# One value tile behind each first projection, linear values and gate in one product, slot information turned for two experts at once, and fewer filler matmuls

**Trace summary.** One profiled execution on the slowest core, in us unless ns is written; L12 is line 12 of the kernel. 1 busy time (PEld: TensorE's weight loads), 2 busy tenths in 40 slices (PEclk: granted clock), 3 DMA queues, 4 the chain that ended last, 5 costly groups with the idle time before them and its releaser, 6 DMA issues. The chain is left out here.

```text
span 833.6 us, 14228 instructions
## 1 busy us (share of the span) xinstructions
PE 741.5 (89%) x5317; PEld 493.5 (59%) x5317; DVE 563.2 (68%) x1275; ACT 444.4 (53%) x940; POOL 115.4 (14%) x92
## 2 busy tenths in 40 slices
PE   5898788989999999999998789999887999999992
PEld 4474443343443434342484458899635799999992
DVE  5755898897999989880096674166766656666651
ACT  0465144546777777779834269522452545565540
POOL 0300000000000000000004010000150015554553
PEclk9999569797999999999999799999997989999997
DMA  6000000000000000000011000000040135555534
GB/s 178 1 1 1 8 2 1 0 3 2 2 2 2 2 1 3 2 2 2 3 31 38 1 10 1 2 2 2 2 142 1 39 73 98 100 120 109 100 35 99
DMA packets 29142, 25.44 MB, mean 31 GB/s; under 512 B 7336, under 2 KB 26798, under 8 KB 28974
## 3 DMA queue, kind: packets, MB, share of 16 engines
q1 hardware_dynamic: 19812, 18.19, 7.9%
q0 software_dynamic: 6912, 4.72, 5.3%
q10 hardware_dynamic: 2352, 1.63, 0.7%
HBM read 18.04 MB, written 7.86 MB: 31 GB/s over the span
## 5 line engine op out<-in xcount | busy, mean ns | idle before, releaser
L880 DVE TENSOR_REDUCE pmax<-PS 128x1 f32<-128x512 f32 (+3 forms) x432 | 252.3, 651 | 30.5 <-PE PS L806 19.3
L919 ACT ACTIVATE probs<-PS 128x512 f32<-128x512 f32 x408 | 212.2, 612 | 97.9 <-PE PS L840 66.2
L806 PE MATMUL PS<-ks,qs 48*128 48x512 f32 (+2 forms) x480 | 107.0, 477 | 11.9 <-DVE pmax L880 7.2
L866 PE MATMUL PS<-probs,v 128*32 128x512 f32 (+1 forms) x960 | 115.2, 562 | 1.5 <-ACT o L922 1.4
L840 PE MATMUL PS<-qs,ks 50*128 50x512 f32 (+1 forms) x480 | 96.6, 441 | 9.8 <-DMA qs<-mT 5.2
L806 PEld LDWEIGHTS PS<-ks,qs 48*128 48x128 f32 x480 | 48.3, 205 | 94.1 <-DVE pmax L880 51.7
L1872 POOL DMA_INDIRECT row_sums<-expert_out,slot_index x48 | 77.4, 1613 | 120.7 <-DVE expert_out L1963 90.6
L361 POOL TENSOR_SCALAR xn<-h,mv,rstd 128x192 f32<-128x192 f32 x8 | 9.6, 1198 | 500.9 <-DVE rstd L390 400.5
L840 PEld LDWEIGHTS PS<-qs,ks 50*128 50x128 f32 x480 | 47.9, 200 | 48.2 <-ACT probs L919 18.3
L1910 PE MATMUL PS<-wo_parts,hid_high 128*128 128x384 f32 x240 | 70.1, 362 | 5.8 <-issue 4.8
L1970 DVE SCALAR_TENSOR_TENSOR hid_low<-PS,hid_high 128x320 fp32r<-128x320 f32 x96 | 45.1, 487 | 25.5 <-ACT hid_high L2069 24.9
(11 more groups left out here) (283 smaller groups left out, 1254.5 us busy)
## 6 DMA issues: line engine op xcount, KB each, us to landing
wo<-in_L_ffn_wo SPq DMA_DIRECT2D x8, 576.0 KB, 4.5
wi<-in_L_ffn_wi SPq DMA_DIRECT2D x8, 384.0 KB, 3.6
wi<-in_L_ffn_wi SPq DMA_DIRECT2D x16, 192.0 KB, 4.3
xn<-in_pe ACTq DMA_DIRECT2D x4, 384.0 KB, 6.1
row_sums<-h SPq DMA_DIRECT2D x2, 768.0 KB, 9.6
out<-row_sums SPq DMA_DIRECT2D x2, 768.0 KB, 5.8
qs<-mT SPq DMA_DIRECT2D x48, 4.0 KB
row_sums<-expert_out,slot_index POOLq DMA_INDIRECT x48, 3.6
```

What stands on the lines that cost most here:

```text
L806: mm = nc.tensor.matmul(k.PS[:, banks[i], at * width:(at + 1) * width], qs[rows, 2 * g + pair, qt * P:(qt + 1) * P], ks[rows, 2 * g + pair ...
L866: mm = nc.tensor.matmul(k.PS[HROW * j:HROW * (j + 1), B_PV, start:start + cols], v[:, kt, row:row + HROW], probs[n % PROBS][:, j, at:at + ...
L880: nc.vector.tensor_reduce(row[:, heads, kc], k.PS[:, bank, 0:width * len(pairs)].rearrange("p (a n) -> p a n", n=width), AX.X, ALU.max).th ...
L919: nc.scalar.activation(dst, src, ACT.Exp, scale=SCALE).then_inc(exped, 1)
```

**Starting point.**

| quantity | before |
|---|---|
| median of 3 runs | 845.76 us (843.8 to 845.88) |
| the profiled execution's own time | 835.8 us |
| its span | 833.6 us |
| mean granted TensorE clock | 0.941 of full speed |
| PE busy | 741.5 us (89%) |
| VectorE busy | 563.2 us (68%) |
| ScalarE busy | 444.4 us (53%) |
| GpSimd busy | 115.4 us (14%) |
| filler matmuls (L170) | 226, 56.1 us busy |

**Task.**

```python
h = tok(x)                                                  # S = 2048, D = 192
h = h + softmax_attn(ln(h))                                 # q, k, v = x Wq, x Wk, x Wv; causal; 12 heads
h = h + slot_ffn(ln(h))
def linear_attn(x):                                         # 4 heads of 64
    q, k, v = elu(x @ Wq) + 1, elu(x @ Wk) + 1, x @ Wv      # Wv: 192 x 256
    S, z = cumsum(k v^T), cumsum(k)
    return ((q S) / max(q . z, 1e-6)) @ Wo * sigmoid(x @ Wg)  # Wg: 192 x 192
h = h + linear_attn(ln(h))
def moe(x):                                                 # 8 experts, top 2, 80 slots per group
    gate, idx = top_k(softmax(x @ w_router), 2)
    place = position of the token in its expert's slots (cumsum of one-hot)
    expert_in = dispatch(place) x;  out = combine(gate, place) (relu(expert_in wi) wo)
h = h + moe(ln(h))
```

**Modification.** In the first projections one value tile follows each of the 16 units, where two followed each of the first eight. The linear value and gate weights lie side by side in one tile of 448 columns, so a token tile's values and gate come from one product, and ScalarE reads the bank twice, with a copy and with the sigmoid. The slot information of experts 4 to 7 is kept on partitions 32 to 41, beside that of experts 0 to 3 on partitions 0 to 9; one product with a block unit matrix turns two experts at once, into 20 columns of one bank. GpSimd clears that tile in the routing stage, between its low parts of the rows and those of the first expert's weights. The fillers after the place counts go from 12 to 3, those at the experts' start from 8 to 4.

```diff
 # first projections, TensorE (ScalarE's copies follow the same order)
             for n in range(NU):
                 project(n)
-                if n < NT // 2:
-                    project_v(2 * n)
-                    project_v(2 * n + 1)
+                project_v(n)
                 if n:
                     stack(n - 1)
...
 # linear projection
-    rest = [(what, t) for what in ("turn", "v", "gate") for t in range(NT)]
+    rest = [(what, t) for what in ("turn", "rows") for t in range(NT)]
...
-                    n, m = (DIM1, "v") if what == "v" else (D, "g")
-                    te.wait_ge(w[m].parts, 2)
-                    last = product_xw(nc, k.PS[:, bank, 0:n], w[m].high, w[m].low, slice(0, n),
+                    te.wait_ge(w["vg"].parts, 2)
+                    last = product_xw(nc, k.PS[:, bank, 0:DIM1 + D], w["vg"].high, w["vg"].low, slice(0, DIM1 + D),
                                       k.xT, k.xl, slice(t * P, (t + 1) * P))
...
-                elif what == "v":
-                    last = nc.scalar.activation(lin["v"][:, t, :, 0:D1], ps[:, 0:DIM1].rearrange("p (h d) -> p h d", d=D1), ACT.Copy)
                 else:
-                    last = nc.scalar.activation(lin["gate"][:, t, :], ps[:, 0:D], ACT.Sigmoid)
+                    nc.scalar.activation(lin["v"][:, t, :, 0:D1], ps[:, 0:DIM1].rearrange("p (h d) -> p h d", d=D1), ACT.Copy)
+                    last = nc.scalar.activation(lin["gate"][:, t, :], ps[:, DIM1:DIM1 + D], ACT.Sigmoid)
                 last.then_inc(kept, 1)
...
 # routing
             last.then_inc(made, 1)
-            k.keep_busy(12, 7)
+            k.keep_busy(3, 7)
...
+            nc.gpsimd.memset(moe["infoT"][:, :, :].bitcast(F32), 0.0).then_inc(moe["infoT_cleared"], 1)
             pool.wait_ge(moe["wi_high"], 1)
             nc.gpsimd.tensor_tensor(moe["wil"][:, 0], moe["wi"][:, :, :], moe["wih"][:, 0].bitcast(F32), ALU.subtract).then_inc(moe["wi_low"], 2)
...
 # dispatch
-                        last = nc.vector.tensor_copy(moe["infoT"][:, eh * 4:(eh + 1) * 4, at],
+                        last = nc.vector.tensor_copy(moe["infoT"][eh * INFO_AT:eh * INFO_AT + INFO, :, at],
                                                      k.PS[0:INFO, B_INFO + eh, 0:EHALF].rearrange("p (e c) -> p e c", c=CAP)[:, :, c])
...
 # experts
                 for s in range(ST):
-                    at = (e % 4 * ST + s) * INFO
-                    last = mm(k.PS[:, B_O + e // 4, at:at + INFO], moe["infoT"][:, e, TILE_AT[s] * P:(TILE_AT[s] + 1) * P], moe["unit"][:, :],
-                              start=True, stop=True)
+                    at = (e % 4 * ST + s) * 2 * INFO
+                    last = mm(k.PS[:, B_O, at:at + 2 * INFO], moe["infoT"][:, e, TILE_AT[s] * P:(TILE_AT[s] + 1) * P],
+                              moe["unit"][:, :, :].rearrange("p x m -> p (x m)"), start=True, stop=True)
                 last.then_inc(turned, 1)
 
-            k.keep_busy(8, B_O + 2)
+            k.keep_busy(4, B_O + 2)
             te.wait_ge(moe["unit_made"], 1)
             for u in range(AHEAD):
                 unit(0, u)
-                for e in range(4):
-                    turn_info(4 * u + e)
+                for e in range(2):
+                    turn_info(2 * u + e)
...
-                dve.wait_ge(turned, E)
+                dve.wait_ge(turned, E // 2)
...
 # memory
-            w = {m: Weights(nc, k, f"w1_{m}", a[f"L1_attn_W{m}"]) for m in "kqvg"}
+            w = {m: Weights(nc, k, f"w1_{m}", *(a[f"L1_attn_W{x}"] for x in m)) for m in ("k", "q", "vg")}
...
-            "infoT": k.sb("slot_infoT", [INFO, E, SLOTS], F32R),
-            "unit": k.sb("info_unit", [INFO, INFO], F32R),
+            "infoT": k.sb("slot_infoT", [INFO_AT + INFO, E // 2, SLOTS], F32R),
+            "unit": k.sb("info_unit", [INFO_AT + INFO, 2, INFO], F32R),
```

More of the change, by code:

```diff
@@ L69 @@
 C_ALL = C_SPARE + 1
-INFO = 2 + E
+INFO, INFO_AT = 2 + E, P // 4
 M_SEL, M_TURN = 0, NP
@@ L204, with __init__ @@
 class Weights:
-    def __init__(self, nc, k, name, src):
-        n = src.shape[1]
-        self.nc, self.src = nc, src
+    def __init__(self, nc, k, name, *srcs):
+        n = sum(src.shape[1] for src in srcs)
+        self.nc, self.srcs = nc, srcs
         self.raw = k.sb(name, [P, 2, n])
@@ L217, in load @@
     def load(self, eng):
-        for rows, at, where in ((slice(0, P), 0, slice(0, P)), (slice(P, D), 1, slice(0, DB)), (slice(P, D), 1, slice(DB, P))):
-            eng.dma_start(self.raw[where, at, :], self.src[rows, :]).then_inc(self.landed, 16)
+        first = 0
+        for src in self.srcs:
+            cols = slice(first, first + src.shape[1])
+            first += src.shape[1]
+            for rows, at, where in ((slice(0, P), 0, slice(0, P)), (slice(P, D), 1, slice(0, DB)), (slice(P, D), 1, slice(DB, P))):
+                eng.dma_start(self.raw[where, at, cols], src[rows, :]).then_inc(self.landed, 16)
     def split(self, pool):
-        pool.wait_ge(self.landed, 48)
+        pool.wait_ge(self.landed, 48 * len(self.srcs))
         self.nc.gpsimd.tensor_copy(self.high[:, :, :], self.raw[:, :, :]).then_inc(self.parts, 1)
@@ L710, in _ @@
                 nc.scalar.activation(parts[:, n % RING, 0, :], k.PS[:, B_QK + n % 2, :], ACT.Copy).then_inc(high, 1)
[L711 to L716, removed]
+                act.wait_ge(v_made, n + 1)
+                nc.scalar.activation(v[:, n, 0:H0 * VW].rearrange("p (h d) -> p h d", d=VW)[:, :, 0:DK0],
+                                     k.PS[:, B_V + n % 2, 0:D].rearrange("p (h d) -> p h d", d=DK0),
+                                     ACT.Copy).then_inc(v_kept, 1)
                 if n and PROJ[n - 1][0] == 0:
@@ L1710, in write_info @@
                 nc.vector.tensor_copy(info[:, :, :, 1], k.cst[:, C_PIDX:C_PIDX + 1].unsqueeze(2).to_broadcast([P, NT, 2])).then_inc(written, 1)
-                nc.vector.tensor_copy(moe["unit"][:, :], k.cst[0:INFO, C_ID:C_ID + INFO]).then_inc(moe["unit_made"], 1)
+                ident = k.cst[0:INFO_AT + INFO, C_ID:C_ID + 2 * INFO_AT].rearrange("p (x m) -> p x m", x=2)[:, :, 0:INFO]
+                nc.vector.tensor_copy(moe["unit"][:, :, :], ident).then_inc(moe["unit_made"], 1)
                 nc.vector.tensor_copy(high, gate).then_inc(written, 1)
@@ L1716, in keep_info @@
             def keep_info(g):
+                if g == 0:
+                    dve.wait_ge(moe["infoT_cleared"], 1)
                 for eh in range(2):
@@ L1976, in turned_info @@
                 def turned_info(at):
-                    x = ST * INFO + 1 if at >= 2 else ST * INFO
-                    return (k.PS[:, B_O:B_O + 2, at:at + 4 * x].rearrange("p b (e x) -> p b e x", x=x)[:, :, :, 0:ST * INFO]
-                            .rearrange("p b e (s m) -> p b e s m", m=INFO)[:, :, :, :, 0])
+                    x = ST * 2 * INFO + 1 if at >= 2 else ST * 2 * INFO
+                    return (k.PS[:, B_O, at:at + 4 * x].rearrange("p (e x) -> p e x", x=x)[:, :, 0:ST * 2 * INFO]
+                            .rearrange("p e (s b m) -> p b e s m", b=2, m=INFO)[:, :, :, :, 0])
                 def by_bank(x):
@@ L2164, in program @@
             "place": k.sb("moe_place", [P, NT, E]),
-            "infoT": k.sb("slot_infoT", [INFO, E, SLOTS], F32R),
-            "unit": k.sb("info_unit", [INFO, INFO], F32R),
+            "infoT": k.sb("slot_infoT", [INFO_AT + INFO, E // 2, SLOTS], F32R),
+            "unit": k.sb("info_unit", [INFO_AT + INFO, 2, INFO], F32R),
+            "infoT_cleared": k.sem("slot_infoT_cleared"),
             "unit_made": k.sem("info_unit_made"),
```

**Forecast.** TensorE was taken to end last in most of the four places changed. Savings of 2.2 + 2.7 + 0.6 + 1.5 + 0.8 = 7.8 us gave 838.0 us, between 833.5 and 843.0.

**Outcome.** Change in run time: -1.4%.

| quantity | before | after |
|---|---|---|
| median | 844.78 us (843.67 to 845.88, 4 runs) | 834.50 us (828.88 to 834.94, 4 runs) |
| ratio to before | | 0.9858, 95% interval 0.9821 to 0.9894 |
| span of the profiled execution | 833.6 us | 826.8 us |
| mean granted TensorE clock in it | 0.941 | 0.948 |
| filler matmuls (L170) | 226 | 213 |

The kernel is 10.3 us faster by the medians and 12 us by the ratio (0.0142 x 844.78); the forecast was 7.8 us, to 838.0, between 833.5 and 843.0. The two profiled executions differ by only 6.8 us.

The account below looks back on a forecast made before the run.

Parts of the forecast that it names:

- First projections: Query, key and value projections: moved value tiles partly fill TensorE's own wait in the late half; net 0.8 us saved.
- Turning: Slot information's turning at the experts: forty products become twenty, saving half the lower end of 4 to 8 us, 2.2 us.
- Routing: Fillers after the place counts: three instead of twelve end before VectorE does, saving 2.7 us.
- slower case: GpSimd's memset in routing stretches VectorE's scalar_tensor_tensor 3 us, lower clock costs 4, late projections 3: 849 us; chance of slower 0.04.
- Expert fillers: Fillers at the experts' start: dropping four of them should give 0.6 us.
- Linear projection: Value and gate in one product: 1.05 us instead of 1.16 per token tile, 1.5 us saved after one later ScalarE store.

**Why the direction was right and the forecast gain too small.**

The kernel got 10.3 us faster by the medians (12 us by the ratio, which is 832.8 us and below the forecast range of 833.5 to 843.0); the forecast was 7.8. The two largest causes are the turning of the slot information, 3.2 us of matmul time in the first pair of traces and 3.6 us when it alone was undone, and the TensorE clock in the first projections, which in the kernel before (two value tiles behind each of the first eight units) falls to half in some executions and costs 8.8 us there (the stage took 45.3 us in one trace of that kernel and 54.1 in another), 2.4 to 2.6 us on the average of many executions. Behind them come the linear projection, 1.7 us, the slot mixture, 0.6 to 2.1 us, and routing, 0.4 to 1.2 us; dispatch gave 0.6 us back. Together this makes 7.7 to 10.6 us, and what is left of the measured gain is not assigned. That the forecast came within a few microseconds is in part luck: it had turning and first projections 2.6 to 3.2 us too low and the slot mixture at nothing, and routing with the expert fillers 2.1 to 2.9 us too high.

**First projections: the step that failed.** The forecast was 0.8 us saved, because the moved value products would fill part of TensorE's waits. It took from the chain of waits that closes the run that TensorE ends last in most of the four places; that chain begins at 661.91 us, with the expert stage, and says nothing of the other three. At equal clock the stage became 1.3 us longer (46.6 against 45.3 us): the early half ended 1.3 us sooner, nearly all of it won before its first stack product, and the late half took 2.7 us more. Between stack products the four banks that query and key share set the pace of the early half: a query and key pair went only from 6.54 to 6.47 us, though two value products of 0.55 us had left it, and ScalarE's wait for the stack grew from 0.64 to 1.36 us. The forecast had said as much, that a pair shortens by less than the products taken out cost. In the late half TensorE had no wait to fill: a pair went from 4.03 to 5.11 us, the whole price of two value products.

What the forecast left out is the clock, which was at full speed in this stage in the one trace of the kernel before that it was read from. In a second trace of the same kernel TensorE waited 0.77 and 1.51 us at the passage between the halves, the granted clock fell to half at about 70.4 us, and the late half ran at 0.51. With one value tile behind each unit these waits are 0.23 and 0.95 us, and the stage took 46.6 us in all four traces that have the new order. The waits are the cause, and not the place of the value products: with the old order kept and nine fillers put into the two waits, the stage took 45.3 us, and the kernel became 2.4 us faster by the ratio (0.9971, 0.9944 to 0.9998) and 2.9 by the medians. The new order alone gave 2.6 us by the medians (ratio 0.9958, 0.9923 to 0.9993), and putting the old one back into the changed kernel cost 4.4 us in four runs.

How often the clock falls can be read from the granted clock of every execution, its mean over the span. With the old order and no fillers in the waits it is 0.921 to 0.929 in 15 of 36 executions (in 10 of 31 without the five slowest, of 849.2 us and more) and 0.932 or more in the others; with the new order or the fillers it is 0.934 or more in all 36. Of the eight executions with a trace, the two with a low mean are the two with the long stage. In the kernel before, the executions with a low mean came 6.5 us later on average in one set of 13 runs and 7.0 in another of 17; 11 of these 30 are low, so the fall costs some 2.5 us of the average, an estimate from these numbers. That an execution without a trace lost its clock at this place is inferred from its mean. Why the clock falls in one execution and stays in another with the same waits is open.

The Trainium skill, "TensorE: Matmul & The Clock Gate", section "What's actually happening", says that the throttled state is the default, that activity releases it, and that the monitoring does not start anew with the kernel, so that the moment of a change varies from run to run. The traces agree that the same code need not behave alike, 45.3 and 54.1 us; that this is the reason no run shows. The release does not show here: at half clock TensorE counts as busy for 16.00 of the 16 us from 70 to 86 us, and the clock stays at 0.51.

**Turning: right mechanism, term too small.** Halving the products was forecast at 2.2 us, half of the lower end of 4 to 8 us, which were read from a rounded 1% of the chain. The working does not give this: half of 4 is 2.0, and a rounded 1% of 833.6 us can be anything from 4.2 to 12.5 us. In that chain, read in order of time, the forty products stand with 2.32 and 3.33 us, of which half is 2.8. They took 5.79 us and the twenty 2.56, so 3.2 us went: a product of 20 columns costs 0.13 us and one of 10 costs 0.12, so half the products is about half the time, and the second half had partly run at 1.2 GHz. In the second trace of the kernel before, where more ran at half clock, the stretch to the first output product was 18.9 us, 5.4 more than after.

**Routing: one term right, given back by another.** Cutting twelve fillers to three took VectorE's wait for the block's end from 3.10 to 0.54 us, 2.6 of the forecast 2.7. But the clearing of the information tile by GpSimd held VectorE: its scalar_tensor_tensor took 5.51 us instead of 3.39. The forecast had this in its slower case and not in its sum. With the clearing moved to where GpSimd waits anyway, the instruction was back at 3.39 us and routing 2.1 us shorter; the kernel's time, 833.87 us against 834.50, hardly followed, and in its trace dispatch and the experts' start took 3.2 us more.

The Trainium skill, "SBUF — State Buffer", section "Who interferes with whom", says that a VectorE instruction with two inputs in SBUF contends with a GpSimd instruction that reads SBUF, and not with one that only writes it. The trace differs: this instruction reads two SBUF tensors, started 0.24 us after a clearing of 2.22 us that only writes, and ended behind the GpSimd work that followed. The measurement decides: the clearing held it. The trace's spans of GpSimd are rough, but the kernel with the clearing moved away, where the instruction took 3.39 us again beside the same low parts, does not rest on them.

**Expert fillers: no gain.** The first expert product comes 2.55 us after the stage's start both with eight fillers and with four, so the forecast 0.6 us was not on the path.

**Linear projection: right.** Values and gate of a token tile were forecast at 1.05 us in one product; they take 1.03 us instead of 1.16, and the stage fell from 101.5 to 99.8 us: 1.7 us where 1.5 were forecast.

**Slot mixture: not in the sum.** With value and gate weights in one tile GpSimd splits three tiles instead of four; VectorE's small instruction into d_maxes beside it ends with GpSimd's last low part in both kernels and takes 0.59 us instead of 1.00, and TensorE waits 0.76 us for it instead of 1.18. In the four traces with separate weights the 32 products that follow took 2.70 to 2.79 us, at half clock; in the four with joined ones 1.51 us, at full. VectorE's instruction and the window of those products before:

```profile
457.72 1.00 DVE L1144 TENSOR_SCALAR d_maxes<-mix,d_neg_max 128x4 f32<-128x4 f32 x1
```

```profile
461.30:464.00 2.70, 2.63 (x32) 1.46 (x33) 0.93 (x3) 1.51 (x3) 0.00 (x0) 0.54 0.00 0
```

and after:

```profile
456.13 0.59 DVE L1144 TENSOR_SCALAR d_maxes<-mix,d_neg_max 128x4 f32<-128x4 f32 x1
```

```profile
459.30:460.80 1.50, 1.44 (x32) 0.94 (x32) 0.92 (x3) 1.47 (x3) 0.00 (x0) 1.00 0.00 0
```

The stage took 46.2 to 47.8 us in four traces with separate weights and 45.4 to 45.6 in four with joined ones, whatever else they changed. That the shorter wait is what keeps the clock up is argued from these rows; no run changed it alone.

**Left out of the forecast and small.** Dispatch became 0.6 us longer. The softmax attention, which the change does not touch, took 350.0 to 350.2 us in the four traces with the old order of the value tiles and 347.4 to 352.9 in the four with the new one, 350.7 on average: the 2.9 us by which it differs in the first pair are scatter. Why only the new order shows such scatter is open.

**What to carry to other kernels.**

One trace shows one course of the clock: where TensorE waits twice within a few microseconds ahead of a long stretch, look at the granted clock of that stretch in a second trace, and at the mean granted clock of every execution on record, before an order of work is called neutral, and price the stretch at either level. Work moved from a stretch bound by shared banks into one bound by TensorE can save little where it leaves and cost its full price where it arrives: here 1.3 us were won and 2.7 lost. A GpSimd instruction put in ahead of others moves all that follows it on that engine; look at what VectorE does beside it, and put it where GpSimd waits anyway.

**What was not expected of the hardware.**

Waits of 0.77 and 1.51 us, with 2.1 us of matmuls between them, came before a fall of the clock that then cost 8.8 us in the stage; at half clock the engine counted as busy without a break and the clock did not rise by the end of the window at 86 us. And a clearing by GpSimd that only writes held a VectorE instruction with two SBUF inputs: 5.51 us instead of 3.39.
